# Where GpSimd issues the row gathers of later slabs in a fused embedding and interaction kernel

### What does this kernel compute?

```
e = stack([tbl_f[ids[:, f]] for f in range(32)], axis=1)     # (1024, 32, 32)
x0 = prev = e
for W in (filter_0, filter_1):                               # (32*32, 128), (32*128, 128)
    z = einsum('bhd,bmd->bhmd', x0, prev).reshape(b, h * m, d)
    prev = relu(einsum('bpd,pn->bnd', z, W))
    outs.append(prev)
z = sum(concatenate(outs, axis=1), axis=-1)                  # (1024, 256)
h = concatenate([z, dense_ctx], axis=1)
h = relu(h @ W_top1 + b_top1); h = relu(h @ W_top2 + b_top2)
y = h @ W_top3
```

### What does the change do?

Two constants change. GATHER_AT lists the steps of layer two behind which GpSimd issues one gather each, PACE how many gathers it issues behind each of tiles 0 to 3. The 32 gathers and their order stay; what changes is where they stand in GpSimd's stream among its additions.

```diff
-GATHER_AT = [1, 3, 5, 7, 9, 11]
-PACE = 2
+GATHER_AT = [1, 2, 3, 4, 5, 7, 9, 11]
+PACE = 1
```

### What does the profiler show before the change?

How to read it: one execution, slowest core, us unless ns; L and a number is a source line. 1 busy time by engine, 2 the same in 40 slices (tenths; PEclk the granted TensorE clock), 3 DMA queues, 4 the chain that set the end, 5 groups by cost and what they waited for, 6 DMA issues and landing times.

```text
span 236.7 us, 3880 instructions; the slowest of 8 cores (234.5 to 236.7 us)
## 1 busy us (share of the span) xinstructions
PE 230.2 (97%) x1009; PEld 178.4 (75%) x1009; DVE 186.7 (79%) x592; ACT 176.1 (74%) x613; POOL 165.8 (70%) x177
## 2 busy tenths in 40 slices
PE   7999999999989999999999999999999999999995
PEld 7768775676766778877788668876787678888894
DVE  2568976889798967999696977989696729698972
ACT  2379988674978768985899569976899579988631
POOL 5436588997986994999969774686729672968840
PEclk9999999999999999999999999999999999999999
DMA  5474179879985699769655787444406533445300
GB/s 70 124 170 162 36 175 203 165 145 239 220 194 112 142 246 266 148 110 240 165 93 111 138 205 218 89 90 89 90 12 122 99 64 64 89 89 111 68 3 0
DMA packets 13822, 30.62 MB, mean 129 GB/s; under 512 B 2296, under 2 KB 4376, under 8 KB 13800
## 3 DMA queue, kind: packets, MB, share of 16 engines
q0 software_dynamic: 5344, 16.26, 37.3%
q1 hardware_dynamic: 8456, 14.12, 21.4%
HBM read 13.85 MB, written 0.79 MB: 62 GB/s over the span
## 4 chain that ended last, share of the span: by engine, by line
PE 84%; DVE 8%; issue 5%; ACT 2%; DVEq 0%
PE mix L1038 23%; PE mix L1039 22%; PE mix L1040 22%; PE layer_ps L1011 8%; DVE prod L845 3%; DVE pairs L790 2%; PE layer_ps L1003 2%; ACT prod L670 1%; PE mix L985 1%; PE layer_ps L985 1%; PE sums_ps L994 1%; PE mix L1136 1%; PE layer_ps L1109 1%; PE layer_ps L1014 0%; PE sums_ps L1063 0%
## 5 line engine op out<-in xcount | busy, mean ns | idle before, releaser
L670 ACT ACTIVATE prod<-mix,x 128x128 f32<-128x128 f32 x420 | 116.0, 385 | 29.9 <-PE mix L1040 28.1
L845 DVE SCALAR_TENSOR_TENSOR prod<-mix,x,prod 128x128 f32<-128x128 f32 x348 | 95.2, 343 | 27.4 <-ACT prod L670 18.8
L1038 PE MATMUL mix<-w_hi,cur_hi 128*128 128x512 f32 x255 | 113.0, 443 | 1.1 <-DVE prod L845 1.0
L1040 PE MATMUL mix<-w_hi,cur_lo 128*128 128x512 f32 x255 | 99.8, 391 | 0.0
L1039 PE MATMUL mix<-w_lo,cur_hi 128*128 128x512 f32 x255 | 99.8, 391 | 0.0
L1038 PEld LDWEIGHTS mix<-w_hi,cur_hi 128*128 128x128 f32 x255 | 47.9, 188 | 19.7 <-issue 5.5
L1039 PEld LDWEIGHTS mix<-w_lo,cur_hi 128*128 128x128 f32 x255 | 48.0, 188 | 15.1 <-issue 6.7
L1040 PEld LDWEIGHTS mix<-w_hi,cur_lo 128*128 128x128 f32 x255 | 47.8, 188 | 10.4
L596 POOL TENSOR_TENSOR part<-prod 128x512 f32<-128x512 f32 x30 | 47.4, 1582 | 5.0 <-DMA prod<-prod 4.9
L587 POOL DMA_DIRECT2D prod<-prod x30 | 28.1, 936 | 30.6 <-DVE prod L845 24.7
L670 ACT ACTIVATE prod<-mix,x_twice 128x128 f32<-128x128 f32 x148 | 41.2, 389 | 7.2 <-PE mix L1040 7.0
(11 more groups left out here) (93 smaller groups left out, 133.0 us busy)
## 6 DMA issues: line engine op xcount, KB each, us to landing
prod<-prod POOLq DMA_DIRECT2D x30, 512.0 KB, 4.9
window<-fields_scratch SPq DMA_DIRECT2D x24, 256.0 KB, 5.8
prod<-in_w SPq DMA_DIRECT2D x4, 512.0 KB, 7.1
base<-fields_scratch SPq DMA_DIRECT2D x6, 256.0 KB, 5.6
top<-in_top SPq DMA_DIRECT2D x2, 512.0 KB
fields_scratch<-land SPq DMA_DIRECT2D x12, 64.0 KB
base_last<-fields_scratch SPq DMA_DIRECT2D x9, 64.0 KB, 3.6
window_last<-fields_scratch SPq DMA_DIRECT2D x9, 64.0 KB, 3.3
```

The source lines that it names most:

```text
L670: op = nc.scalar.activation(prod[:, tile % PROD_TILES, i, cols], bank_of(n * STEPS + s)[:, cols], ACT.Copy, scale=scale_of(n, j, h))
L845: nc.vector.scalar_tensor_tensor(so_far, came, scale_of(n, j, h), so_far, ALU.mult, ALU.add).then_inc(macs_done, 1)
L1038: nc.tensor.matmul(bank[:], hi, w1_hi[:, cols], start=True, stop=False)
L1040: nc.tensor.matmul(bank[:], lo, w1_hi[:, cols], start=False, stop=True).then_inc(mix_done, 1)
```

### What were the times without the change?

| | us |
|---|---|
| median of 3 runs | 239.32 |
| lowest, highest | 238.75, 240.62 |
| profiled execution, its time | 238.97 |
| its span on the slowest core | 236.7 |
| spans of all cores | 234.5 to 236.7 |
| TensorE busy | 230.2 |
| VectorE busy | 186.7 |
| ScalarE busy | 176.1 |
| GpSimd busy | 165.8 |
| DMA issued by GpSimd | 16.26 MB |

### What did the forecast say?

TensorE was taken to set the time, only its waits for a bank counting. From 239.3 us, 0.6 us of stops behind slow products was subtracted, giving 238.7 us, range 236.8 to 240.9.

### Faster or slower?

Run time went up by 1.5%.

| | before | after |
|---|---|---|
| median, us | 239.33 | 242.92 |
| lowest, highest | 238.75, 240.62 | 242.19, 244.12 |
| profiled execution, its time | 238.97 | 244.12 |
| its span on the slowest core | 236.7 | 241.9 |

The ratio is 1.0149 (95% interval 1.0121 to 1.0178). The prediction said 238.7 us (236.8 to 240.9); the time lies above the range.

The account below looks back on a forecast made before the run.

Parts of the forecast that it names:

- TensorE sets the time: Whole span: TensorE idles 6.5 us, the chain of waits is 84% TensorE; only its waits for a bank count.
- the idle 1.4 us ahead of the sixth gather: GpSimd before step 11's gather at 27.55 us: idle time that the seventh of eight gathers would take.
- the early gathers would only put off the first add by DMA: GpSimd ahead of tile 0: the eighth gather ends near 29.9 us, the first add comes some 0.6 us after its 29.51.
- one gather fewer behind tiles 0 to 3: Beside VectorE's products of pairs: perhaps 0.5 to 1 us of TensorE's stops goes; 0.6 us entered the sum.
- fewer slow products of pairs: VectorE's products beside gathers and adds: one gather fewer there would remove stops of TensorE, 0.79 and 0.22 us.
- the 3.39 us: VectorE's product of pairs at 49.90 us, beside a gather and the add following each other; 0.64 to 0.68 us elsewhere.
- GpSimd's earlier work: Behind tiles 0 to 3, one gather each: 4 x 1.25 - 0.6, 4.4 us earlier by tile 3, less any waits for VectorE.
- later slabs have their fields tiles ahead of their pairs: Slabs 4 to 7: last gather two tiles later, yet still tiles before their pairs; no size given.
- The way to the slower side that was named: Two or three more 3.4 us products before a needed bank, slab 5's late fields: 3 us, 242.3 us; over 1% slower: 0.10.

Follow-up runs that it names:

- the early part alone: Against the changed kernel, two gathers again behind each of tiles 0 to 3, with the eight early gathers kept in steps 1 to 11: 244.26 us, ratio 1.0204.

### Why was the prediction wrong?

**What the loss is.** The change lets GpSimd issue seven or eight gathers in a row between 19 and 30 us where four or five went before, on the cores of one die. While they run, the counts that TensorE adds behind its steps reach the other engines late there: by up to 6 us on the slowest core, where step 10's last matmul started at 25.74 us and ScalarE could take its bank only at 32.23. TensorE works ahead into its six PSUM banks meanwhile, and then has none: it stopped for 1.9 to 2.7 us on cores 4 to 7, while on cores 0 to 3, where all eight gathers went out without a pause as well, nothing of the kind happened. After the stop it ran at half clock on three of these four cores, 1.7 us more on core 5. With the same eight gathers spaced out over steps 1 to 15 the kernel took 239.49 us, ratio 1.001 (0.998 to 1.004): the spacing is the cause, not the number nor the thinner pace behind the tiles. It is not enough by itself, as the calm die shows, and it does not start the late counts, which the kernel before and the spaced-out one have too; it decides how long they go on.

**That TensorE sets the time, and only its waits for a bank can be won or lost: right for the larger part.** It is how the stop came about. The 1.7 us of half clock behind it are a loss without a wait, which the prediction did not have.

**That the idle 1.4 us ahead of the sixth gather were free, and the seventh could simply take them: wrong, and this is the step that failed.** The prediction counted two more gathers ahead of the first add as 0.6 us of GpSimd's time and as nothing for TensorE. The row was [1.40 <-PE mix L1040] at 27.55 us on core 2 of the kernel before. The matmuls of that step, step 11, had started at 24.51 us and the last of them ended, as modelled, at 25.35:

```profile
24.96 0.39 PE L1040 MATMUL mix<-w_hi,cur_lo 128*128 128x512 f32 x1
```

A gather that starts 2.2 us after the matmul that it waits for is not waiting for the matmul. That idle time was the late count itself, and it worked as a brake: it kept further gathers back until the counts had caught up. With six gathers and these waits taken away the kernel took 240.47 us (ratio 1.005, 1.002 to 1.008); with eight and the waits kept at every second step it took 239.49. The trace had a second sign: cores 4 to 7 of the same execution had the sixth gather without this pause, as on core 5, and the prediction rested on one core:

```profile
26.16 1.25 POOL L539 DMA_INDIRECT land<-in_table,idx  x1 [0.27 <-PE mix L1040]
```

**That the early gathers would only put off the first add by DMA, by 0.6 us: too small on the affected die.** That add moved from 29.51 us (core 2 before) to 34.09 us on core 5. Counted from the start of slab 1's last gather it came after 10.7 us before (core 2) and after 11.5 us in the changed kernel on core 1, whose counts came in time: 0.8 us later, near the forecast.

**That one gather fewer behind tiles 0 to 3 is worth 0.6 us: not shown, and its reason did not hold.** The calm die's median span was 235.4 us after the change, against 236.5 and 236.0 us on the two dies before, but the median of a die moves by as much from one execution to the next. The kernel with the gathers spaced out has the same thinner pace and no stop, and took 239.49 us against 239.39, ratio 0.998 to 1.004, where 0.6 us less would be 0.9975. The reason given was fewer slow products of pairs. Their sum over the span was 21.9 to 25.5 us on the eight cores before, 23.7 in the mean, and 20.7 to 26.7 us after, 24.0 in the mean. Products took 1.73 us (43.34) and 2.19 us (65.73) elsewhere on core 2 before, so the 3.39 us were not the one exception that the prediction made of them. GpSimd's earlier work, forecast as 4.4 us by tile 3, was 1.5 us on core 2, by the start of tile 3's add by DMA (48.85 against 50.38 us).

**That later slabs have their fields tiles ahead of their pairs: wrong, though it cost TensorE nothing here.** VectorE waited for a late window or its last part on seven of eight cores of the changed kernel, up to 2.09 us for slab 7 (158.33 us on core 2) and up to 1.60 us for slab 5 (core 3), and on no core before. No wait of TensorE followed. In the run that thinned the pace and left six early gathers, slab 3's window came late by 1.89 us on core 0, and TensorE stopped 2.13 us behind it.

**The way to the slower side that was named** (slow products of pairs met by GpSimd's adds, late fields of slab 5, 242.3 us) came near in its time, by luck, but not in its cause. On the slowest core the products of pairs took less in all than on that of before, 23.2 against 24.4 us, and slab 5's later fields cost TensorE nothing.

**The slowest core in numbers.** Core 5 took 241.9 us, 6.5 us more than the median of the calm die: 2.69 us of the stop, 1.7 us of half clock, 0.46 us ahead of step 14, and 1.2 us in which TensorE waited for slab 0's rows at the start, a wait that core 7 of the kernel before has too (0.6 us); together 6.1. Core 7, with a stop of 2.35 us and the full clock, took 237.3, only 1.9 us more than the calm die. Core 4, with a stop of 2.63 us and a mean clock of 0.992, took 239.3, 3.9 us more, of which the clock is (1 - 0.992) x 239.3 = 1.9. So by an estimate from these two the stop and the clock behind it count for about the same.

**A matmul's row, and the number of counts.** In the Trainium skill, "Perfetto Trace Analysis", section "Tensor Engine Instruction (MATMUL, LD_WEIGHTS)", the end of a matmul is an estimate, and its semaphore update is pushed only once PSUM has acknowledged the writes, and then has to spread to the other engines. The trace agrees that a matmul's row is no proof that others know of it: here 6 us lay between the two. In the Trainium skill, "DMA: Bandwidth & Descriptors", section "Why a DMA increments its semaphore by 16 and not by 1", all 16 engines post a count for each transfer issued by GpSimd. The trace agrees: on core 0, where the records are complete, slab 2's semaphore has 65 records with four gathers and 65 with four plain copies, 4 x 16 and one at the end of the execution. So the number of the DMAs' own counts is not the difference between the two.

**What stays open.** Why the gathers hold up TensorE's counts and not VectorE's; why it is one die in each execution (cores 0 to 3 in the profiled execution before; by their spans 4 to 7 in all five of the changed kernel, and 0 to 3 with the early part alone); and whether it is the number of gathers in flight or the time for which they go on. On the die with late counts the trace also lacks most records of the gathers' own counts (slab 2: 8 to 14 a core in place of about 65), and it lacks them from the first gathers of slab 0 on, long before the run of gathers; what the two have to do with each other is not shown. The copies that took the gathers' place also took less of GpSimd's time and had pauses of 0.8 us, so that the form of the transfer is not parted from its pace. Every execution here comes with its records, so none tells whether an unrecorded one would do the same.

### What carries over to other kernels?

Idle time in front of an instruction is not spare until it is known what ended it: set the start beside the start of the matmul named as the releaser, and if they are microseconds apart, the wait is a late count and may be holding something back. Where gathers are issued beside matmuls whose counts other engines wait for, a wait on the consumer's progress every few gathers is worth trying; here, on the affected die, five in a row cost 0.22 us at most, six cost 0.5%, seven or eight cost 1.5 to 2.0%, and eight that wait for every second step cost nothing. Look at all cores before a change to DMA timing: the slowest core sets the time, and one die can behave otherwise than the other.

### What was not expected of the hardware?

- Completion counts of TensorE came up to 6 us late on the four cores of one die during a run of gathers, then six of them within 0.3 us, while VectorE's count reached TensorE within 0.06 us in the same stretch.
- The same happened in the kernel before, for 3.1 us on core 3, at a cost of 0.22 us to TensorE: six banks of 0.68 us each hide about 4 us, an estimate.
- On the other die of the same executions eight gathers went out without a pause over 0.31 us (changed kernel, cores 0 to 3), and no count was late.
- Eight plain copies of the same size in the same places of GpSimd's stream left no late count on any of the eight cores (238.51 us).
- A stop of 1.9 to 2.7 us of TensorE was followed by a stretch at 1.2 GHz on three of four cores (mean clock 0.992 or 0.993), while core 7, stopped for 2.35 us, kept 2.4 GHz.
